# Second linear attention: denominators by column groups in one bank, one reciprocal, a 0/1 product that spreads it, and queries kept undecayed

## The chip, the cores and the metric

One Trainium2 chip, one of its cores. The metric is the device time of one execution in microseconds; lower is better. Everything is float32 but for the 0/1 comparison tiles of the router, which are bfloat16.

## The reference, cut to what matters

2048 tokens of width 512 run through two layers: a gated linear attention with a mixture of 16 experts, and then a non-causal linear attention with a layer that a router sends 256 of the 2048 tokens through. The change is in the linear attention of the second layer. Cut to that (16 heads of width 32, so 4 heads per 128 columns):

```python
Q = relu(x @ Wq.T + bq); K = relu(x @ Wk.T + bk); V = x @ Wv.T + bv      # heads of 32
decay = exp(-pos / n)
Q = Q * decay;  K = K * decay
KV = einsum('bhnd,bhne->bhde', K, V)          # 32x32 per head, over all tokens
Ksum = K.sum(axis=2)
Z = 1.0 / (einsum('bhnd,bhd->bhn', Q, Ksum) + 1e-6)
out = einsum('bhnd,bhde->bhne', Q, KV) * Z    # then @ Wo.T + bo, residual, layer norm, router score
```

With the token's own decay left out of Q, the ratio is the same if the 1e-6 is divided by that decay: Q·KV / (Q·Ksum + 1e-6·exp(pos/n)).

## The kernel before, in words

The program runs in blocks with a barrier of all engines between them: `gated_linear_attention`, `route_and_shared`, `experts`, `linear_attention_sums`, `linear_attention`, `selected_layer`. Tokens are taken in NB = 4 blocks of 512 (BW), each of BT = 4 tiles of 128 rows; features in KT = 4 groups of 128, each with 4 heads. `k.qt` holds the queries transposed: for each feature group m a 128 x 2048 tile.

`linear_attention_sums` (604 to 783 us of the trace) turns x, makes the queries (ScalarE writes relu into `k.qt`, line 1370), multiplies them by the decay on GpSimd (line 1346), makes the decayed keys, and sums x·k and k over all tokens. At its end `k.ksum` holds for each feature group m a 128x128 block matrix, with a head's key sum spread over the head's own 32 columns (line 1488), so that one product with the queries gives every row of a head that head's denominator.

`linear_attention` (783 to 925 us) has its order written out by hand, engine by engine, with semaphores. The class `Ring` gives out three PSUM banks (5, 6, 7) in the order of its list of tasks: TensorE waits until a task's bank has been drained by the task three places earlier, and readers wait until the ring's count says that their task is filled. For a block n of tokens:

- TensorE, `denominator(n, m)`: one product 128x128 by 128x512 per m, each into a bank of its own (16 in all). A float32 product appears in the trace as two MATMUL instructions.
- ScalarE, `guesses(n)`: copies the bank out with 1e-6 added, then Ln, then Exp(-x): a first guess of the reciprocal (16 times each, with table loads between Ln and Exp).
- GpSimd, `product_of`: den times guess; VectorE, `inverse`: (product - 2) times guess, one Newton step with its sign turned (the sign is taken back by scale=-1.0 on `kvo`, line 1698); then inverse times query into `out_t`, on VectorE for n < 2 and on GpSimd (`quotient`) for n >= 2.
- TensorE: `("out", n, i)` for the block's four tiles, four products each of `out_t` with `kvo` (line 1750).
- VectorE: `residual(n, i)` (lines 1794 to 1799) drains the bank, adds it to the rows and takes layer-norm statistics; then `shifts(n)` waits for GpSimd's rstd (lines 1628, 1629), ScalarE normalises (line 1647), `score(n)` (line 1830) makes the router scores, and `compare(n-1)` ranks scores against each other (lines 1843 to 1855), with TensorE's `spread` and `count`.
- GpSimd, `bases(n)` (line 1596): x plus normalised x into one of two tiles, which SyncE stores to the output (line 1581). A tile is used again only when its store has landed.
- SyncE, in this order for each n: store of the block's rows to `rows_kept` (line 1571, waits for the scores), at n = 2 also the first eight weight chunks of `selected_layer` (line 1577), then the four output stores. The chunks go over `k.xnt`, in which `den` and part of `guess` lie, and so wait for all sixteen `out_t`.

VectorE's order over the whole block is the loop at line 1861: in step n it takes residual(n-1, i) and inverse(n, i) in turns, then shifts(n-1), score(n-1), compare(n-2). After the last compare it picks the 256 tokens and writes their numbers (line 1913). The next block, `selected_layer`, begins when all five engines are through, SyncE's wait for the output stores included (line 1584), and first gathers the picked rows.

## Time and profile before

| | us |
|---|---|
| median of three runs | 1155.62 (1152.67 to 1158.43) |
| profiled execution, its own time | 1152.21 |
| its span | 1150.3 |
| TensorE busy, share of the span | 1039.8, 90% |
| VectorE / ScalarE / GpSimd busy | 481.7 / 297.6 / 240.9 |
| `linear_attention_sums` | 604.0 to 783.2 |
| `linear_attention` | 783.2 to 925.2 |
| `selected_layer` | 925.2 to 1150.3 |

PE is TensorE's matmul, PEld its weight load, DVE VectorE, ACT ScalarE, POOL GpSimd, SP SyncE; a q behind a name is the engine's queue. Times in the views are microseconds from the start of the span. PEclk is TensorE's granted clock as a share of 2.4 GHz. The blocks of the program are read off the first and last instructions of their lines. In the timeline, back-to-back instructions of one line are merged (x8 is eight of them), and the idle time before them stands in brackets with what ended it.

### The profile page before, as it was taken

The numbers are of one execution on the slowest core, as the hardware profiler recorded it, in microseconds if no ns is written. First come the engines' busy times: TensorE is split into PE (matmuls) and PEld (weight loads), VectorE is DVE, ScalarE is ACT, GpSimd is POOL, SyncE is SP. The second block draws the span as 40 slices with busy tenths as digits, with TensorE's granted clock in tenths as the row PEclk, the third lists the DMA queues.
The fourth block names the chain that finished last, engine by engine and source line by source line (L and its number), as shares of the span: only waits on it lengthen the run. The fifth ranks groups of instructions, "written<-read, shape, count | busy, mean of one in ns | idle before, by whom it ended". The sixth has DMA issues, their size and how long they took to land. (4 is left out here: it accounts for less than half of the span.)

```text
span 1150.3 us, 10888 instructions
## 1 busy us (share of the span) xinstructions
PE 1039.8 (90%) x3888; PEld 608.3 (53%) x3888; DVE 481.7 (42%) x980; ACT 297.6 (26%) x607; POOL 240.9 (21%) x280
## 2 busy tenths in 40 slices
PE   7799899999979999999979999997987449898998
PEld 3444444644367777777534444443333348675775
DVE  5585855556122222221054333114677826772001
ACT  2315233610001111111102111114843522442000
POOL 2212111003700000000037746422475320000000
PEclk9899999999989999999989999998988569998999
DMA  9700000302577776674243202000066834222440
GB/s 354 286 1 0 1 1 0 133 24 83 199 235 228 224 212 214 214 220 154 76 144 110 74 12 62 0 1 10 20 140 146 261 120 147 85 99 74 146 147 19
DMA packets 52854, 134.45 MB, mean 117 GB/s; under 512 B 5265, under 2 KB 21905, under 8 KB 49985
## 3 DMA queue, kind: packets, MB, share of 16 engines
q1 hardware_dynamic: 42640, 106.95, 29.7%
q0 software_dynamic: 5664, 18.35, 4.7%
q10 hardware_dynamic: 4496, 8.46, 1.9%
q8 instruction: 31, 0.51, 0.2%
q14 instruction: 23, 0.18, 0.0%
HBM read 95.73 MB, written 38.29 MB: 117 GB/s over the span
## 5 line engine op out<-in xcount | busy, mean ns | idle before, releaser
L746 PE MATMUL ps<-arena 128*128 128x256 f32 x640 | 142.5, 382 | 9.1 <-DVE arena L1205 9.1
L746 PEld LDWEIGHTS ps<-arena 128*128 128x128 f32 x640 | 122.4, 192 | 33.0 <-issue 16.8
L2151 PE MATMUL ps<-arena,xnt 128*128 128x256 f32 x448 | 101.6, 386 | 4.0 <-DVE arena L2298 2.8
L2151 PEld LDWEIGHTS ps<-arena,xnt 128*128 128x128 f32 x448 | 86.1, 194 | 19.4 <-issue 5.8
L1262 POOL DMA_INDIRECT arena<-expert_out,small x32 | 34.2, 1069 | 270.6 <-DMA expert_out<-arena 261.6
L1144 PE MATMUL ps<-arena 128*128 128x512 f32 (+1 forms) x192 | 86.7, 600 | 0.0
L1750 PE MATMUL ps<-arena 128*128 128x512 f32 x128 | 65.7, 658 | 12.3 <-DVE rows L1794 9.8
L1218 DVE TENSOR_TENSOR arena<-ps,arena 128x256 f32<-128x256 f32 x32 | 13.6, 425 | 138.3 <-ACT arena L1171 138.3
L746 PE MATMUL ps<-xnt,arena 128*128 128x512 f32 x160 | 69.7, 592 | 0.0
L463 PE MATMUL ps<-arena,xnt 128*128 128x512 f32 x128 | 58.3, 600 | 2.1 <-DVE arena L662 1.9
L455 PE MATMUL ps<-arena 128*128 128x512 f32 x128 | 57.3, 595 | 1.0 <-ACT arena L384 1.0
L1395 PE MATMUL ps<-arena,rows 128*128 128x512 f32 x128 | 57.4, 592 | 0.0
L1144 PEld LDWEIGHTS ps<-arena 128*128 128x128 f32 (+1 forms) x192 | 35.2, 189 | 41.5 <-issue 41.5
L1424 PE MATMUL ps<-xnt,arena 128*128 128x512 f32 x128 | 56.9, 592 | 0.0
L1418 PE MATMUL ps<-arena,xnt 128*128 128x512 f32 x128 | 55.6, 592 | 0.0
L1750 PEld LDWEIGHTS ps<-arena 128*128 128x128 f32 x128 | 25.7, 209 | 50.5 <-issue 27.1
L812 PE MATMUL ps<-arena 128*128 128x512 f32 (+1 forms) x96 | 45.7, 627 | 7.2 <-DVE arena L854 7.2
L746 PEld LDWEIGHTS ps<-xnt,arena 128*128 128x128 f32 x160 | 30.3, 190 | 37.4 <-issue 37.3
L1459 DVE TENSOR_TENSOR arena<-ps,arena 128x512 f32<-128x512 f32 x16 | 11.1, 691 | 92.0 <-PE ps L1424 91.9
L959 POOL DMA_INDIRECT expert_in<-rows,small x32 | 31.4, 981 | 67.9 <-DVEq L1009 58.4
L1171 ACT ACTIVATE arena<-ps 128x256 f32<-128x256 f32 x32 | 12.3, 384 | 116.8 <-PE ps L746 116.8
L463 PEld LDWEIGHTS ps<-arena,xnt 128*128 128x128 f32 x128 | 23.5, 190 | 35.9 <-issue 28.9
(326 smaller groups left out, 1528.0 us busy)
## 6 DMA issues: line engine op xcount, KB each, us to landing
xnt<-in_chunks_dram SPq DMA_DIRECT2D x48, 512.0 KB, 3.4
arena<-in_w_expert_dram SPq DMA_DIRECT2D x16, 1408.0 KB, 6.2
arena<-in_w_expert_dram SPq DMA_DIRECT2D x16, 768.0 KB, 5.3
rows_kept<-rows SPq DMA_DIRECT2D x4, 2052.0 KB, 12.5
expert_in<-arena SPq DMA_DIRECT2D x1, 8192.0 KB, 34.0
arena<-expert_in SPq DMA_DIRECT2D x64, 128.0 KB, 6.4
expert_out<-arena ACTq DMA_DIRECT2D x16, 512.0 KB, 6.6
out_dram<-arena SPq DMA_DIRECT2D x16, 256.0 KB, 2.0
```

The lines of the kernel that those rows point to most:

```text
L455: mm = pe.matmul(ps[:, i, :], ot[:, i % 2, j, :], w_og[:, j, :], start=False, stop=(j == KT - 1))
L463: pe.matmul(ps[:, i, :], xnt[n % 2][:, j, i * P:(i + 1) * P], w_ig[:, j, :], start=(j == 0), stop=False)
L746: mm = pe.matmul(out, w[:, j, lo:lo + P], x[:, j, :], start=(j == 0), stop=(j == KT - 1))
L812: mm = pe.matmul(k.ps[:, outer.bank(("down", n, i)), :], k.h_shared[n % 2][0:FROWS[m], m, i * P:(i + 1) * P], down[0:FROWS[m], m, :], star ...
L959: pool.indirect_dma_start(out=k.expert_in[:, :], out_offset=bass.IndirectOffsetOnAxis(ap=k.give[slot][:, t:t + 1], axis=0), in_=rows[:, t, ...
L1144: mm = pe.matmul(ps[:, down_bank[a], :], k.he[p][0:FROWS[m], m, a * P:(a + 1) * P], w[0:FROWS[m], m, :], start=(m == 0), stop=(m == FM - 1))
L1262: pool.indirect_dma_start(out=k.taken[q % 8], out_offset=None, in_=k.expert_out[:, :], in_offset=bass.IndirectOffsetOnAxis(ap=k.take[slot] ...
L1395: mm = pe.matmul(ps[:, j, :], rows[:, t, D + j * P:D + (j + 1) * P], kt[:, t % 2, :], start=(t == 0), stop=(t == NT - 1), skip_group_check ...
L1418: mm = pe.matmul(bank(("Q", n, m)), w_q[:, j, m * P:(m + 1) * P], xnt[n % 2][:, j, :], start=(j == 0), stop=(j == KT - 1))
L1424: mm = pe.matmul(bank(("K", n, i)), xnt[n % 2][:, j, i * P:(i + 1) * P], w_k[:, j, :], start=(j == 0), stop=(j == KT - 1))
L1750: mm = pe.matmul(bank(("out", n, i)), out_t[n % 2][:, m, i * P:(i + 1) * P], kvo[:, m, :], start=(m == 0), stop=(m == KT - 1))
L2151: mm = pe.matmul(bank((what, i))[:, hh * SEL:(hh + 1) * SEL], chunk(what, i)[:, j, hh * P:(hh + 1) * P], ht[:, j, :], start=(j == 0), stop ...
```

## The change

- `k.ksum` gets another form: for block n and feature group m, a 128x32 matrix whose column 4n+g holds the key sum of head g. Sixteen products with 32 columns each, four per column group of the array, add up in one PSUM bank: row 32m + 4n + g holds the denominators of head g of group m for the 512 tokens of block n.
- One add on VectorE (the 1e-6 divided by the decay, loaded as `eps_rows`), one reciprocal of the 128x512 tile. `spread_heads`, loaded, is 0/1; a product of its 32 rows of group m with those of the reciprocal gives the 128 rows of (n, m) (`inverses`, task "z"), and VectorE multiplies that bank by the queries into `out_t` (`quotient`).
- ScalarE's guesses, GpSimd's products and quotients and VectorE's Newton steps go, and so do the decay of the queries on GpSimd and the load of `decay_row` (1 MB, spread over 128 partitions).
- `den`, `guess` leave `k.xnt`; SyncE asks for the eight weight chunks behind the first store of rows (n = 0), no longer behind the third.

```diff
--- before.py
+++ after.py
...
@@ -1333,17 +1333,13 @@
...
                     x = rows[:, n * BT + i, 0:D]
                     pool.tensor_tensor(x, x, b_o, ALU.add)
-                for m in range(KT):
-                    pool.wait_ge(s["q_out"], n * KT + m + 1)
-                    q = k.qt[:, m, n * BW:(n + 1) * BW]
-                    pool.tensor_tensor(q, q, decay_row[:, n * BW:(n + 1) * BW], ALU.mult)
                 if n + 1 < NB:
                     norm_scale(k, pool, n + 1)
                 for i in range(BT):
...
@@ -1485,7 +1481,7 @@
             vk = bank(("vk",)).rearrange("p (a b) -> p a b", b=P)
             for g in range(4):
                 r = slice(g * DK, (g + 1) * DK)
-                dve.tensor_copy(k.ksum[r, :, r], ksum[r, :, :])
+                dve.tensor_copy(k.ksum[r, :, g:g + (NB - 1) * (DK + 4) + 1:DK + 4], ksum[r, :, 0:NB])
             ring.full(dve, ("vk",))
             for g in range(4):
                 r = slice(g * DK, (g + 1) * DK)
@@ -1501,9 +1497,8 @@
     put = Place(k.arena, k.attention_at, k.arena_size)
     out_t = [put(KT, BW) for _ in range(2)]
 
-    free = Place(k.xnt, 0, 3 * KT * D)
-    den = [free(KT, BW), free(KT, BW)]
-    guess, product, inv = [free(KT, BW), put(KT, BW)], put(2, BW), put(2, BW)
+    eps_rows, spread_heads = put(BW), put(NB, P)
+    den, inv = put(BW), put(BW)
     kvo, router, junk, diagonal, base = put(KT, D), put(D), put(D), put(BT, P), put(2, D)
     onehot = [put(SEL // 2).bitcast(BF16) for _ in range(4)]
     number = put(NT).bitcast(BF16).rearrange("p (a b) -> p a b", b=2)
@@ -1539,15 +1534,15 @@
     higher, ahead = tiny(NT, PARTS), tiny(NT)
 
     tasks = []
-    tasks += [("den", 0, m) for m in range(KT)] + [("kvo", m) for m in range(KT)]
-
-    after = {(0, 0): [(1, 0), (1, 1)], (0, 1): [(1, 2), (1, 3)], (0, 2): [(2, 0), (2, 1)], (0, 3): [(2, 2), (2, 3)]}
-    after.update({(1, i): [(3, i)] for i in range(BT)})
+    tasks += [("den",)] + [("kvo", m) for m in range(KT)] + [("z", 0, m) for m in range(KT)]
+
     for n in range(NB):
         for i in range(BT):
-            tasks += [("out", n, i)] + [("den", *which) for which in after.get((n, i), [])]
+            tasks.append(("out", n, i))
...
@@ -1564,14 +1559,15 @@
 
         @block.sync
         def _(sp):
+            sp.dma_start(eps_rows, io["eps_rows"]).then_inc(s["rows_in"], 16)
+            sp.dma_start(spread_heads, io["spread_heads"]).then_inc(s["rows_in"], 16)
             sp.dma_start(router, io["w_router"].partition_broadcast(P)).then_inc(s["router_in"], 16)
             for n in range(NB):
                 sp.wait_ge(s["score_out"], (n + 1) * BT)
                 sp.wait_ge(s["rms_out"], n + 1)
                 sp.dma_start(k.kept.rearrange("(t p) d -> p t d", p=P)[:, n * BT:(n + 1) * BT, :],
                              rows[:, n * BT:(n + 1) * BT, :]).then_inc(k.rows_stored, 16)
-                if n == NB - 2:
-                    sp.wait_ge(s["out_t"], NB * KT)
+                if n == 0:
                     sp.wait_ge(s["kvo_out"], KT)
                     for i in range(SLOTS):
                         sp.dma_start(k.xnt[:, i * CH:(i + 1) * CH], io["chunks"][i]).then_inc(k.chunk_in[i], 16)
@@ -1596,33 +1592,7 @@
                     pool.tensor_tensor(base[:, t % 2, :], rows[:, t, 0:D], rows[:, t, D:2 * D],
                                        ALU.add).then_inc(s["base_out"], 1)
 
-            def product_of(n, m):
...
-                                   ALU.mult).then_inc(s["product_out"], 1)
-
-            def quotient(n, m):
...
-                                   ALU.mult).then_inc(s["out_t"], 1)
-
...
-                if n < 2:
-
-                    for m in range(KT):
-                        product_of(n, m)
-                elif n < NB:
-                    product_of(n, 0)
-                    for m in range(1, KT):
-                        product_of(n, m)
-                        quotient(n, m - 1)
-                    quotient(n, KT - 1)
...
-            def guesses(n):
-
-                for m in range(KT):
...
-                    act.activation(den[n % 2][:, m, :], bank(("den", n, m)), ACT.Copy,
...
-                    act.activation(guess[n % 2][:, m, :], den[n % 2][:, m, :], ACT.Ln).then_inc(s["ln_out"], 1)
-                for m in range(KT):
-                    act.wait_ge(s["ln_out"], n * KT + m + 1)
-                    act.activation(guess[n % 2][:, m, :], guess[n % 2][:, m, :], ACT.Exp,
...
-            guesses(0)
...
+                act.activation(kvo[:, m, :], bank(("kvo", m)), ACT.Copy).then_inc(s["kvo_out"], 1)
...
-            guesses(1)
             for n in range(NB):
-                if n + 2 < NB:
-                    guesses(n + 2)
...
-            def denominator(n, m):
-                ring.free(pe, ("den", n, m))
-                pe.matmul(bank(("den", n, m)), k.ksum[:, m, :], k.qt[:, m, n * BW:(n + 1) * BW],
-                          start=True, stop=True).then_inc(ring.filled, 1)
-
-            for m in range(KT):
-                denominator(0, m)
+            def inverses(n, m):
+
+                g = slice(m * DK, (m + 1) * DK)
+                ring.free(pe, ("z", n, m))
+                pe.matmul(bank(("z", n, m)), spread_heads[g, n, :], inv[g, :], start=True,
+                          stop=True).then_inc(ring.filled, 1)
+
+            for n in range(NB):
+                for m in range(KT):
+                    mm = pe.matmul(bank(("den",))[m * DK:(m + 1) * DK, :], k.ksum[:, m, n * DK:(n + 1) * DK],
+                                   k.qt[:, m, n * BW:(n + 1) * BW], start=(n == 0), stop=(n == NB - 1),
+                                   skip_group_check=True)
+            mm.then_inc(ring.filled, 1)
...
+            pe.wait_ge(s["inverse_out"], 1)
+            pe.wait_ge(s["rows_in"], 16 * 2)
+            for m in range(KT):
+                inverses(0, m)
...
-                    for which in after.get((n, i), []):
-                        denominator(*which)
+                    if n + 1 < NB and i % 2 == 0:
+                        inverses(n + 1, i)
+                        inverses(n + 1, i + 1)
...
-            def inverse(n, m):
...
-                dve.scalar_tensor_tensor(inv[:, q % 2, :], product[:, q % 2, :], -2.0, guess[n % 2][:, m, :],
-                                         ALU.add, ALU.mult).then_inc(s["inverse_out"], 1)
-                if n < 2:
-                    dve.wait_ge(s["inverse_out"], q + 1)
-                    dve.tensor_tensor(out_t[n % 2][:, m, :], inv[:, q % 2, :], k.qt[:, m, n * BW:(n + 1) * BW],
-                                      ALU.mult).then_inc(s["out_t"], 1)
+            def quotient(n, m):
+
+                ring.full(dve, ("z", n, m))
+                if n >= 2:
+                    ring.full(dve, ("out", n - 2, BT - 1))
+                dve.tensor_tensor(out_t[n % 2][:, m, :], bank(("z", n, m)), k.qt[:, m, n * BW:(n + 1) * BW],
+                                  ALU.mult).then_inc(s["out_t"], 1)
+                dve.wait_ge(s["out_t"], n * KT + m + 1)
+                dve.sem_inc(ring.empty(("z", n, m)), 1)
 
             def shifts(n):
 
@@ -1856,23 +1812,21 @@
                                               rows[:, u, 2 * D:2 * D + 1], c(k, "earlier"), ALU.is_equal,
                                               ALU.mult, accum_out=higher[:, u, 0:1]))
 
+            dve.wait_ge(s["rows_in"], 16 * 2)
+            ring.full(dve, ("den",))
+            dve.tensor_tensor(den, bank(("den",)), eps_rows, ALU.add).then_inc(s["den_out"], 1)
+            dve.wait_ge(s["den_out"], 1)
+            dve.sem_inc(ring.empty(("den",)), 1)
+            dve.reciprocal(inv, den).then_inc(s["inverse_out"], 1)
             done(dve.memset(higher, 0.0))
             done(dve.memset(one, 1.0))
...
+                for i in range(BT):
+                    if n:
+                        residual(n - 1, i)
+                    if n < NB and i % 2 == 0:
+                        quotient(n, i)
+                        quotient(n, i + 1)
                 if n:
                     shifts(n - 1)
...
@@ -2429,7 +2383,13 @@
     for n in "kvo":
         out[f"b_{n}"] = f[f"L1_attn_b{n}"]
     out["b_q"] = np.ascontiguousarray(f["L1_attn_bq"].reshape(KT, P).T)
-    out["decay_row"] = np.exp(-np.arange(T, dtype=np.float32) / np.float32(T))
+    eps, heads = np.ones((KT, DK, BW), np.float32), np.zeros((KT, DK, NB, P), np.float32)
+    for n in range(NB):
+        here = np.arange(n * BW, (n + 1) * BW, dtype=np.float32)
+        eps[:, 4 * n:4 * n + 4, :] = np.float32(1e-6) * np.exp(here / np.float32(T))
+        for h in range(4):
+            heads[:, 4 * n + h, n, h * DK:(h + 1) * DK] = 1
+    out["eps_rows"], out["spread_heads"] = eps.reshape(P, BW), heads.reshape(P, NB, P)
     out["w_router"] = f["L1_ffn_w_router"]
```

## Rows read from the trace of the kernel before

**Rows 1.** Stretches: us, busy PE, PEld, DVE, ACT, POOL (instructions), PEclk, DMA share, GB/s.

```profile
604.00:783.20 179.20, 177.34 (x496) 85.22 (x497) 53.64 (x86) 32.00 (x50) 89.92 (x81) 1.00 0.14 41
783.20:925.20 142.00, 100.05 (x356) 45.70 (x356) 97.61 (x229) 73.08 (x128) 67.17 (x65) 0.82 0.45 121
```

**Rows 2.** DVE's timeline in the attention block: start, us, what.

```profile
803.78 0.69 DVE L1794 TENSOR_TENSOR rows<-ps,rows 128x512 f32<-128x512 f32 x1 [1.22 <-PE ps L1750]
...
824.68 0.16 DVE L1819 SCALAR_TENSOR_TENSOR small<-small 128x4 f32<-128x4 f32 x1
...
831.55 0.69 DVE L1794 TENSOR_TENSOR rows<-ps,rows 128x512 f32<-128x512 f32 x1
...
842.74 0.67 DVE L1809 SCALAR_TENSOR_TENSOR arena<-arena,xnt 128x512 f32<-128x512 f32 x1
...
853.44 0.34 DVE L1855 SCALAR_TENSOR_TENSOR arena<-ps,rows,con 128x128 f32<-128x128 f32 x1
...
857.13 0.69 DVE L1794 TENSOR_TENSOR rows<-ps,rows 128x512 f32<-128x512 f32 x1
...
867.07 0.67 DVE L1809 SCALAR_TENSOR_TENSOR arena<-arena 128x512 f32<-128x512 f32 x1
...
877.54 0.34 DVE L1855 SCALAR_TENSOR_TENSOR arena<-ps,rows,con 128x128 f32<-128x128 f32 x1
...
889.53 0.18 DVE L1799 BATCH_NORM_AGGREGATE small<-small 128x2 f32<-128x6 f32 x1
...
891.12 0.16 DVE L1819 SCALAR_TENSOR_TENSOR small<-small 128x4 f32<-128x4 f32 x1 [1.41 <-POOL small L1629]
892.17 0.69 DVE L1830 CUSTOM_DVE_ANT_0 arena<-rows,arena 128x512 f32<-128x512 f32 x1 [0.88 <-ACT rows L1647]
...
921.24 0.32 DVE L1913 CAST small<-small 128x2 uint32<-128x2 f32 x1
```

**Rows 3.** The end of the block on POOL and on SP's queue (timelines).

```profile
919.38 3.37 POOL L1596 TENSOR_TENSOR arena<-rows 128x512 f32<-128x512 f32 x2 [10.68 <-DMA out_dram<-arena]
...
879.72 6.93 SPq L1577 DMA_DIRECT2D xnt<-in_chunks_dram  x8
...
905.57 0.38 SPq L1571 DMA_DIRECT2D rows_kept<-rows  x1
```

**Rows 4.** DMA issues, 783 to 925 us: KB each, median us to landing.

```profile
rows_kept<-rows SPq DMA_DIRECT2D x4, 2052.0 KB, 12.5
out_dram<-arena SPq DMA_DIRECT2D x16, 256.0 KB, 2.0
...
arena<-in_w_router_dram SPq DMA_DIRECT2D x1, 256.0 KB, 3.3
```

**Rows 5.** PE's timeline, first block: products by column groups (L470) and row groups (L482).

```profile
41.00 1.07 PE L470 MATMUL ps<-arena 128*32 128x512 f32 x8
...
46.88 1.14 PE L482 MATMUL ps<-arena,xnt 32*128 32x512 f32 x8
```

**Rows 6.** PE's timeline in the attention block.

```profile
808.74 1.88 PE L1732 MATMUL ps<-arena 128*128 128x512 f32 x4
...
842.73 10.46 PE L1750 MATMUL ps<-arena 128*128 128x512 f32 x24
857.88 6.16 PE L1750 MATMUL ps<-arena 128*128 128x512 f32 x8 [4.68 <-DVE rows L1794]
```

**Rows 7.** Two DVE operations: a reciprocal by shape; the score's ns min/median/max.

```profile
L631 DVE RECIPROCAL xnt<-xnt 128x512 f32<-128x512 f32 x4 | 13.4, 3354 | 0.1
...
L1830 DVE CUSTOM_DVE_ANT_0 arena<-rows,arena x16: 691/1525/1830, 827.1 to 896.7; 128x512 f32<-128x512 f32 x16
```

**Rows 8.** Short stretches for the clock, columns as in rows 1.

```profile
853.00:855.00 2.00, 0.20 (x1) 0.00 (x0) 1.93 (x9) 0.40 (x1) 1.59 (x2) 1.00 0.35 131
855.00:857.00 2.00, 0.00 (x0) 0.00 (x0) 1.92 (x10) 0.00 (x0) 2.00 (x2) 0.76 0.76 287
...
863.00:865.00 2.00, 2.00 (x18) 1.49 (x16) 1.93 (x4) 0.00 (x0) 2.00 (x2) 1.00 0.91 236
```

More of the change, by code:

```diff
@@ L1106, in _ @@
                 sp.wait_ge(k.y_stored[p], 16 * (NE // 2))
-            for to, what in ((k.b_k, "b_k"), (k.b_v, "b_v"), (k.b_o, "b_o"), (k.decay_row, "decay_row")):
+            for to, what in ((k.b_k, "b_k"), (k.b_v, "b_v"), (k.b_o, "b_o")):
                 sp.dma_start(to, io[what].partition_broadcast(P)).then_inc(k.combined["biases_in"], 16)
@@ L1335, in _ @@
                 if n == 0:
-                    pool.wait_ge(s["biases_in"], 16 * 5)
+                    pool.wait_ge(s["biases_in"], 16 * 4)
                 if n + 1 < NB:
@@ L1366, in _ @@
                 if n == 0:
-                    act.wait_ge(s["biases_in"], 16 * 5)
+                    act.wait_ge(s["biases_in"], 16 * 4)
                 for m in range(KT):
@@ L1692, in compare @@
                                    accum_out=higher[:, u, part:part + 1]).then_inc(compared_out["act"], 1)
-            guesses(0)
             for m in range(KT):
                 ring.full(act, ("kvo", m))
-                act.activation(kvo[:, m, :], bank(("kvo", m)), ACT.Copy, scale=-1.0).then_inc(s["kvo_out"], 1)
+                act.activation(kvo[:, m, :], bank(("kvo", m)), ACT.Copy).then_inc(s["kvo_out"], 1)
                 act.wait_ge(s["kvo_out"], m + 1)
                 act.sem_inc(ring.empty(("kvo", m)), 1)
-            guesses(1)
             for n in range(NB):
-                if n + 2 < NB:
-                    guesses(n + 2)
                 norm(n)
@@ L1752, in _ @@
                     mm.then_inc(ring.filled, 1)
-                    for which in after.get((n, i), []):
-                        denominator(*which)
+                    if n + 1 < NB and i % 2 == 0:
+                        inverses(n + 1, i)
+                        inverses(n + 1, i + 1)
                 if n >= 1:
```

45 lines of the change are left out of this document (5 added, 40 removed).

## The prediction

> **What bounds the kernel now.** I read the stretches first. While the queries are made, TensorE is busy 177.3 of 179.2 us, so nothing that another engine gives up there moves the end. In the attention block it is busy 100.1 of 142.0 us at a mean clock of 0.82, and VectorE 97.6 [rows 1]. So the change is worth what it takes from that block.
>
> The order of time on VectorE says where the block's time goes [rows 2]; each row there begins a leg. The first bank of outputs is read at 803.8, 20.6 us after the block began. Then come: the reading of block 0's outputs, laced with the Newton steps of block 1 (to 824.7), the norm and scores (to 831.6), the outputs of block 1 (to 843.4), scores (to 853.4), compare (to 857.1), outputs of block 2 (to 867.7), scores (to 877.5), compare (to 881.2), outputs of block 3 (to 889.7), then 31.9 us of scores, compares and selection, to 921.6. VectorE's last instruction is not the block's end, though. GpSimd got a free tile for its last two sums only at 919.4, because the output stores before it sat behind the last store of rows, asked for at 905.6 [rows 3] and 12.5 us on its way; their own stores take 2.0 us [rows 4]. That tail ends the block at 925.1, 3.5 us behind VectorE.
>
> **The change, leg by leg.**
>
> Before the block: the decay product of the queries (GpSimd), the 1 MB load and the smaller copies into the key sums all lie beside a TensorE that is full [rows 1]: nothing. If that cover were gone, the GpSimd products would still not be waited for, since their only reader is the next block. Bounds: 0 and 2 us (the idle time of TensorE there).
>
> Leg 1, block start to the first output. Two 128x512 products take 4 instructions, 1.88 us with the tail, 1.72 without [rows 6]: 0.86 us each. Sixteen denominators in a row would take 13.8 us. But four products with 32 columns, one per column group, took 1.07 us together, and four of 32 rows each, one per row group, 1.14 [rows 5]: the groups run beside each other. So 16 products take 4 x 1.0 = 4 us and end at 787.2. The new wait of VectorE, for the two loads, lies ahead of all its work (only memsets are behind it): a 256 KB load landed in 3.3 us [rows 4], the second is issued 0.4 us later, so about 787.2 too. Add 0.7, reciprocal 3.35 [rows 7]: 791.3. Meanwhile `kvo` runs on TensorE and ScalarE, done at about 791. The first products "z" are ready at 792.3; four multiplications by the queries at 0.7, the last one late because its product shares a bank with the first: 795.3. TensorE's last product of output 0 is through at 796.7, against 803.8. **Gain 7.1.** Bounds: with groups one after another the add would begin at 797.7 instead of 787.2, gain -3.4; without any clock or load trouble no more than 7.5. I take 7.1, as the rows have just these shapes.
>
> The Trainium skill (VectorE: DVE Perf Modes, "First, the fixed hardware budget") says that the reciprocal runs iterative-divide steps with a repeat count of 8; at the clock that the skill gives the engine that would be an estimated 4.3 us for 512 elements and leg 1 would gain 6.2. The trace's four reciprocals of this very shape took 3.35 us, and the sum goes by them.
>
> Leg 2, outputs of block 0. Before: 803.8 to 824.7, 20.9 us. After, TensorE paces it: three outputs at 3.43 (24 instructions in 10.46 us, less the 0.17 tail, are three [rows 6]), two pairs of z at 1.05 (the 1.14 for a set of four is the nearest row), and the last bank's 1.6 us on VectorE: 14.0. **Gain 6.9**; if a pair does not overlap, 5.5.
>
> Leg 3, norm and scores of block 0. Before 6.9 us, since ScalarE was still in its guesses. After: statistics to shift 1.4 (889.71 to 891.12), to the first score 1.05 (892.17) [rows 2], four scores at 0.85, as no GpSimd tensor work meets them and the score's shortest is 0.69 against a median of 1.53 [rows 7]: 5.9. **Gain 1.0.**
>
> Leg 4, outputs of block 1. Before 11.9: all denominators were done by then and the three banks ran ahead, so VectorE paced it. Here is the cost of the change. The z tasks now sit in the ring: when VectorE comes to output (1,0), the banks hold (1,0), z(2,0), z(2,1), and output (1,1) can't start until VectorE has drained (1,0). TensorE stands idle some 3.7 us first and then does three outputs and a pair with VectorE waiting: 0.7 + 10.3 + 1.05 + 1.6 = 13.7. After an idle stretch its clock falls: work stopped at about 853.2, the clock fell within the next 4 us (mean 0.76 in 855 to 857), and was full again in 863 to 865 [rows 8]; the output in between took 6.16 instead of 3.6 us [rows 6], +2.6. So 16.3. **Loss 4.4**; bounds 1.8 (clock holds) and 13.1 (clock low for all 11.3 us of product work).
>
> Leg 5, scores of block 1: before 10.0; after 1.4 + 1.05 + about 4.6 (two of four scores meet GpSimd's `bases(0)`, whose third tile then waits for a store): 7.1. **Gain 2.9**, 1.8 if all four meet it. Compare 3.7, as before.
>
> Leg 6, outputs of block 2: before 10.6, after 16.3 by the working of leg 4; the idle stretch before it is 8.5 us, so the low clock is sure. **Loss 5.7.**
>
> Leg 7, scores of block 2: before 9.8, after 8.5 (GpSimd's quotients no longer stand before rstd; the scores themselves as before, 6.0). **Gain 1.3.**
>
> Leg 8, outputs of block 3: no z tasks, three outputs run ahead in both. Before 8.5 with a slow output (3,3) after 4.8 us idle; after, the idle stretch is 3.0 us, on the edge: **gain 1.3**, between 0 and 2.6.
>
> Sum at VectorE's end: 7.1 + 6.9 + 1.0 - 4.4 + 2.9 - 5.7 + 1.3 + 1.3 = 10.4, so 911.2.
>
> The tail. SyncE issues eight chunk loads (6.9 us of its queue [rows 3]) behind the first store of rows, now at about 817; those 6 MB take some 22 us (879.3 to 902 before), and queued behind them are the stores of block 0, which GpSimd needs before its third sum. That is over at about 844, and GpSimd's next rstd is due at about 861: 17 us of cover; beyond that every us would count. With the chunks gone from the end, `bases(2)` and the last store of rows go out at about 889, the last sums are stored by 908, and VectorE's 911 ends the block. **Gain 3.5.** What is late next is VectorE's own chain. Bound from below: 0, if stores still come last.
>
> Total 13.9 with the tail; for semaphore hops in the new chain product - multiply - drain, 16 times some 0.05 to 0.1 us between the rows of a timeline, I take off 1: **13 us**. Against the profiled execution (1152.2 = span 1150.3 + 1.9) that gives 1139.2. The median of the runs shown lies 3.4 us above the profiled one, so I forecast 1155.6 - 13 = 1142.6.
>
> **Rivals.**
> (a) *Groups run one after another*, so the change does not do what it says: leg 1 loses 10.5, the pairs 0.7 x 6 = 4.2: 1157.3. The rows of 1.07 and 1.14 us speak against it; for it only that they are sets of four, not of sixteen adding up in one bank. Chance 0.04.
> (b) *Half the gain is given back.* The clock stays low longer in legs 4 and 6 (half of the bound, +4.3 each), or stores still end the block (+3.5), or the start runs at the low clock (+2.6): two of these together give 1149 to 1151. For it: after the gap in [rows 8] the clock took 6 us to return, and TensorE now waits in every leg. Chance 0.14.
> (c) *Slower: the clock never recovers while VectorE and TensorE take turns.* Three outputs and two z sets in legs 2, 4 and 6 all at half speed cost 11.3 + 8.7 + 8.7 = 28.7 more: 1171. Half of the time at the low clock is lost, so it decides once these legs spend 26 us more at it than is counted above. Against it: after 857.9 unbroken work brought the clock back within 6 us, and each of these legs has about 11 us of nearly unbroken work. The Trainium skill (TensorE: Matmul & The Clock Gate, "A second HAM failure mode: psum-queue depth-cycling") describes just this, TensorE idling briefly between groups as banks cycle and the clock swinging between its levels; the trace bears it out for the long gaps alone. Chance 0.03.
> (d) *Slower or same: the early chunk stream holds the stores of block 0 past 861*, so rstd, and with it everything behind, is late, us for us. To undo the gain it has to be late by 30 us. Chance 0.01.
> The forecast has 0.78.
>
> **How the numbers follow.** What a measurement of this kernel can tell from no change is about 0.5%, 5.8 us. Faster by more: the forecast and a third of (b), 0.83; within 0.5%: the rest of (b) and (a), 0.13; slower: (c) and (d), 0.04. Low end 1137: the clock holds in legs 4 and 8 (3.9 less) and the hops cost nothing (1 less), with 0.7 for the spread of the runs. High end 1151: (b).
>
> **What would show it.** Denominators: 32 instructions of 128*32 in about 4 us; reciprocal 3.35; first output read at about 796.7, second block's at 816.6. Two outputs after each gap at 6.2 and 3.4 us. Score rows of block 0 at 0.69. Chunk loads issued at about 817, last output store no later than VectorE's last instruction, the block 13 us shorter, and both other blocks unchanged. It is wrong if z pairs take over 1.5 us, if the clock stays at half for whole legs, or if the block's end still follows a store.

## The result, and the profile after the change

The changed kernel takes 1142.01 us (median of 7 runs, 1138.39 to 1146.59), the kernel before on the same chip 1152.67 us (7 runs, 1148.71 to 1158.43). The ratio of the two sets of runs is 0.992 with a 95% interval of 0.9897 to 0.9943, so 0.8% faster; the medians lie 10.7 us (0.9%) apart. The forecast was 1142.6 us, and the range 1137 to 1151.

The two profiled executions lie 13.8 us apart (own times 1152.2 and 1138.4, spans 1150.3 and 1136.6), which looks like the 13 us of the forecast. It isn't made of the same parts. Cut at the first instructions of each block, and once more at TensorE's first product of line 812 (the shared expert's second half, ahead of the sums), the spans differ in three places:

| part of the span | before | after | gain | forecast |
|---|---|---|---|---|
| start to the product of line 812 | 584.8 | 581.6 | 3.2 | 0 |
| from there to the sums | 19.3 | 15.6 | 3.8 | 0 |
| sums | 179.0 | 179.0 | 0 | 0 |
| attention | 142.1 | 135.0 | 7.1 | 13 |
| what follows | 225.0 | 225.3 | -0.3 | 0 |

The first row is chance. The program is the same there, and most of the difference is one row: eight products of line 508 near the start took 6.12 us before and 3.67 after, and between 4.71 and 5.92 in the twelve other profiled executions. In those twelve, of either kind of kernel, the first row lies between 580.9 and 587.1 us. Without that row of the table 10.6 us are left, and the medians differ by 10.7.

The stretches of after, to be read against [rows 1] (columns as there):

```profile
597.20:776.20 179.00, 177.34 (x496) 85.20 (x496) 51.12 (x86) 32.00 (x50) 70.25 (x65) 1.00 0.14 41
776.20:911.20 135.00, 95.86 (x388) 43.68 (x388) 88.05 (x223) 35.65 (x72) 32.76 (x41) 0.81 0.49 131
```

In the sums GpSimd gave up 19.7 us of work and nothing moved, as foreseen. In the attention block TensorE lost 4.2 us, VectorE 9.6, ScalarE 37.4 and GpSimd 34.4 us of work, and the block 7.1 us of time.

The start of the block on VectorE (timeline: start, us, what, and the idle time before it with what ended it):

```profile
781.03 0.69 DVE L1817 TENSOR_TENSOR arena<-ps,arena 128x512 f32<-128x512 f32 x1 [5.05 <-DMA arena<-in_spread_heads_dram]
781.86 3.35 DVE L1820 RECIPROCAL arena<-arena 128x512 f32<-128x512 f32 x1
...
786.50 3.21 DVE L1767 TENSOR_TENSOR arena<-ps,arena 128x512 f32<-128x512 f32 x4 [1.06 <-PE ps L1682]
793.74 0.69 DVE L1753 TENSOR_TENSOR rows<-ps,rows 128x512 f32<-128x512 f32 x1 [4.04 <-PE ps L1708]
```

The add waits for the second small load, not for the products. After the last of four multiplications (789.71) the output still needs 4 us. TensorE's timeline of the block tells why, and where it stands idle later:

```profile
776.28 3.64 PE L1687 MATMUL ps<-arena 128*32 128x512 f32 x32 [1.53 <-PEq L1321]
779.86 3.96 PE L1695 MATMUL ps<-xnt,arena 128*128 128x512 f32 x8
785.27 1.13 PE L1682 MATMUL ps<-arena 32*128 32x512 f32 x6 [1.46 <-DVE arena L1820]
787.30 1.38 PE L1682 MATMUL ps<-arena 32*128 32x512 f32 x2 [0.90 <-DVEq L1770]
788.61 5.09 PE L1708 MATMUL ps<-arena 128*128 128x512 f32 x8
793.64 1.13 PE L1682 MATMUL ps<-arena 32*128 32x512 f32 x4
794.69 7.13 PE L1708 MATMUL ps<-arena 128*128 128x512 f32 x16
...
814.67 8.83 PE L1708 MATMUL ps<-arena 128*128 128x512 f32 x16 [3.66 <-DVE rows L1753]
...
841.83 9.22 PE L1708 MATMUL ps<-arena 128*128 128x512 f32 x16 [8.26 <-DVE rows L1753]
...
870.33 5.19 PE L1708 MATMUL ps<-arena 128*128 128x512 f32 x8 [3.17 <-DVE rows L1753]
```

L1687 are the sixteen denominators (32 instructions, two to a product), L1695 `kvo`, L1682 the "z" products, L1708 the outputs. One output takes 3.67 us or less at the full clock and two in a row 7.13; the first one took 5.09, and the pairs behind the gaps of 3.66 and 8.26 us took 8.83 and 9.22.

The end of the block on GpSimd and on SyncE's queue, against [rows 3]:

```profile
900.64 2.48 POOL L1592 TENSOR_TENSOR arena<-rows 128x512 f32<-128x512 f32 x2 [10.15 <-DMA out_dram<-arena]
```

and on the queue:

```profile
814.47 6.71 SPq L1573 DMA_DIRECT2D xnt<-in_chunks_dram  x8
...
887.36 0.38 SPq L1568 DMA_DIRECT2D rows_kept<-rows  x1
888.64 14.84 SPq L1577 DMA_DIRECT2D out_dram<-arena  x4
911.27 0.82 SPq L1957 DMA_DIRECT2D small<-in_ln_dram  x2
```

GpSimd's last two sums begin 10 us ahead of VectorE's end (910.77), no longer 2 us ahead of it, and the next block begins 0.5 us behind VectorE, against 3.7 before.

Ahead of the sums VectorE waits for gathered expert rows. Its timeline in the kernel before:

```profile
585.50 1.54 DVE L1281 SCALAR_TENSOR_TENSOR rows<-arena,small,rows 128x512 f32<-128x512 f32 x2 [5.21 <-DMA arena<-expert_out,small]
```

TensorE's there, which waits for VectorE:

```profile
591.99 11.15 PE L812 MATMUL ps<-arena 96*128 96x512 f32 x20 [5.20 <-DVE arena L854]
```

The same two in the kernel after, VectorE first:

```profile
579.17 1.54 DVE L1281 SCALAR_TENSOR_TENSOR rows<-arena,small,rows 128x512 f32<-128x512 f32 x2 [2.05 <-DMA arena<-expert_out,small]
```

and TensorE:

```profile
585.66 10.55 PE L812 MATMUL ps<-arena 96*128 96x512 f32 x20 [2.04 <-DVE arena L854]
```

The legs of the prediction, cut at the same instructions in both traces:

| leg | before | after | gain | forecast |
|---|---|---|---|---|
| 1, to the first output read | 20.6 | 17.5 | 3.1 | 7.1 |
| 2, outputs of block 0 | 20.9 | 14.4 | 6.5 | 6.9 |
| 3, norm, scores | 6.9 | 5.7 | 1.1 | 1.0 |
| 4, outputs of block 1 | 11.9 | 15.9 | -4.1 | -4.4 |
| 5, scores | 10.0 | 7.5 | 2.5 | 2.9 |
| 6, outputs of block 2 | 10.6 | 16.3 | -5.7 | -5.7 |
| 7, scores | 9.8 | 8.5 | 1.3 | 1.3 |
| 8, outputs of block 3 | 8.5 | 7.6 | 0.9 | 1.3 |
| scores, compares, selection to VectorE's end | 31.9 | 33.6 | -1.7 | 0 |
| from there to the next block | 3.7 | 0.5 | 3.2 | 3.5 |

(The two compares of 3.7 us between them didn't change. The hops, priced at 1 us apart, are inside the legs.)

### The profile page after: what moved, and what is told of

Same layout as the page of the kernel before. It is cut to its first block and busy times, and to the rows that moved or that the text cites. A ratio compares the mean times of both kernels' runs of the same rounds, so it can differ in the third digit from the quotient of the medians.

```text
span 1136.6 us, 10816 instructions
## 1 busy us (share of the span) xinstructions
PE 1029.5 (91%) x3920; PEld 603.0 (53%) x3920; DVE 469.6 (41%) x974; ACT 259.5 (23%) x551; POOL 186.9 (16%) x240
## 5 line engine op out<-in xcount | busy, mean ns | idle before, releaser
L1708 PE MATMUL ps<-arena 128*128 128x512 f32 x128 | 64.2, 657 | 15.1 <-DVE rows L1753 15.1
L1708 PEld LDWEIGHTS ps<-arena 128*128 128x128 f32 x128 | 26.1, 211 | 51.5 <-issue 30.9
L746 PEld LDWEIGHTS ps<-xnt,arena 128*128 128x128 f32 x160 | 30.3, 190 | 37.4 <-issue 37.3
L1420 PEld LDWEIGHTS ps<-xnt,arena 128*128 128x128 f32 x128 | 24.3, 190 | 30.6 <-issue 30.6
```

The costliest lines, as they stand in the source:

```text
L746: mm = pe.matmul(out, w[:, j, lo:lo + P], x[:, j, :], start=(j == 0), stop=(j == KT - 1))
L1420: mm = pe.matmul(bank(("K", n, i)), xnt[n % 2][:, j, i * P:(i + 1) * P], w_k[:, j, :], start=(j == 0), stop=(j == KT - 1))
L1708: mm = pe.matmul(bank(("out", n, i)), out_t[n % 2][:, m, i * P:(i + 1) * P], kvo[:, m, :], start=(m == 0), stop=(m == KT - 1))
```

## The experiments

The theory after the result: the block's mechanism is as forecast, with leg 1 too cheap; the 3.8 us ahead of the sums are the removed 1 MB load. Its rival: that all that lies outside the attention block is chance, and the low cost of legs 4 and 6 something other than the ring. The ratios below are to runs of the kernel before on the same chip, and the experiments lie on three chips: the median before was 1155.68 us beside the repeat, the load put back, the late chunks and the changed kernel with four banks; 1151.51 beside the load moved, the kernel before with four banks, five banks and the early tables; 1155.06 beside the late load, the late biases and the last two kernels. Between chips only ratios are compared. Edits are against the changed kernel unless said otherwise, and cut to the lines that matter (`...` for what is left out).

**The changed kernel once more.**

> The changed kernel as it is, beside its variants on one chip. Two profiled executions differed by 13.7 us: 7.0 inside the attention block (142.0 to 135.0), 3.8 between 584.8 and 604.3 us, ahead of it, and 3.2 in the first 17 us of the span, where the program is the same. Theory A: the first two belong to the change and the last is chance, so the kernel is 10.7 us faster than before, ratio 0.991. Rival: all 13.7 belong to it (0.988); or the part ahead of the block is chance too, and only 7 us belong to it (0.994).

1142.63 us (1138.88 to 1146.95), ratio 0.9903 [0.9875, 0.9931]. The block takes 135.1 us and leg 1 17.45; VectorE's wait for the gathered rows is 1.87. These repeat. The block behind it took 228.6 instead of 225.3 us, so that part wanders by 3 us.

**The 1 MB load back, its product with the queries left out.**

```diff
-            for to, what in ((k.b_k, "b_k"), (k.b_v, "b_v"), (k.b_o, "b_o")):
+            for to, what in ((k.b_k, "b_k"), (k.b_v, "b_v"), (k.b_o, "b_o"), (k.decay_row, "decay_row")):
                 sp.dma_start(to, io[what].partition_broadcast(P)).then_inc(k.combined["biases_in"], 16)
...
```

> The changed kernel with the 1 MB load of the decay row put back where it was, behind the three bias loads; nobody reads it. Theory A: the load shares the DMA engines with the gathers of expert rows that GpSimd issues at the same moment; VectorE waits for the first gather 5.2 us as before instead of 2.05, the second half of the shared expert on TensorE starts 3.2 us later and partly at the low clock, and the block ahead of the attention sums is 3.5 to 3.8 us longer: 3.5 us slower than the changed kernel. Rival: the gather's landing varies by itself, the wait stays at 2 us and the time stays.

1147.69 us (1144.44 to 1154.47), ratio 0.994 [0.9919, 0.9961]; 5.1 us above the run of the changed kernel beside it. The waits of before are back, on VectorE's timeline

```profile
585.03 1.54 DVE L1281 SCALAR_TENSOR_TENSOR rows<-arena,small,rows 128x512 f32<-128x512 f32 x2 [5.30 <-DMA arena<-expert_out,small]
```

and on TensorE's:

```profile
591.51 11.07 PE L812 MATMUL ps<-arena 96*128 96x512 f32 x20 [5.29 <-DVE arena L854]
```

So is the gathers' landing time. The DMA issues of this kernel between 570 and 600 us, the median us to landing last:

```profile
arena<-expert_out,small POOLq DMA_INDIRECT x8, 6.2
arena<-in_decay_row_dram SPq DMA_DIRECT2D x1, 1024.0 KB, 7.9
```

and the gathers in the kernel after (the ninth belongs to the next block; the median of the eight is the same):

```profile
arena<-expert_out,small POOLq DMA_INDIRECT x9, 3.9
```

The load shared the DMA engines with the gathers of the expert rows, which VectorE needs before it can hand on what TensorE waits for: in the ten us of the gathers the engines' mean busy share was 1.02 with the load (577 to 587 us of this kernel), and 0.78 without (574 to 584 of the kernel after). The 3.8 us are the load's. The stretch from the product of line 812 to the sums took 19.3 to 19.4 us in all three profiled executions with the load beside the gathers (before, this one, and the kernel before with four banks), and 15.3 to 15.7 in the ten where it is gone or moved and the biases stayed.

**The load moved in the kernel before.** If the load costs 4 to 5 us, a kernel that only moves it should gain them. In a first kernel (edit against the kernel before) it goes to SyncE's next block, with a semaphore of its own. In a second, whose edit stands here, it also waits there for the eight gathers to land and stands behind the load of `Wo`; the first lacks those two lines and sends it ahead of that load. In both GpSimd waits for it before its first use.

```diff
+            for i in range(8):
+                sp.wait_ge(k.taken_in[i], 32)
+            sp.dma_start(k.decay_row, io["decay_row"].partition_broadcast(P)).then_inc(s["decay_in"], 16)
...
```

> The kernel before, with nothing changed but the place of the 1 MB load of the decay row: it is asked for in the next block, where TensorE is full for 179 us, and GpSimd waits for it ahead of its first use. Theory A: the gathers land 3.2 us earlier, VectorE's wait for the first falls from 5.2 to 2 us and the kernel is 3.5 to 5 us faster than before, all of it ahead of the attention sums. Rival: the gain comes only with the rest of the change, and nothing moves.

> The kernel before, with nothing changed but the 1 MB decay load: asked for in the next block behind the load of Wo and only once the eight gathers of that block have landed. With the load merely moved to the front of that block, VectorE's wait ahead of the attention sums did fall from 5.2 to 2.1 us, but there it held up the next gathers: VectorE got them 9.8 us late and TensorE waited 2.5 us for a key tile, and the kernel was no faster. Theory A': the load costs wherever it meets gathers that somebody waits for; out of the way of both it gives 3.5 to 4 us against the kernel before, attention sums begun 4.5 us earlier at the same length of 179 us. Rival: a shift ahead of the sums is always given back by them, and the time stays as before.

Neither shows a gain of 4 to 5 us. Moved: 1153.37 us (1149.08 to 1155.4), ratio 1.000 [0.9981, 1.0018]. Late: 1153.06 (1149.56 to 1158.69), ratio 0.9978 [0.9956, 1.0001]. In both the early wait is gone (2.09 and 2.16 us). In the first one the load met the next gathers instead: VectorE waited 9.82 us for them, TensorE 2.45 us, and the sums took 182.0 us. In the second TensorE began the sums behind 2.53 us of idle time instead of 1.20, and at a clock that was low for part of the first 11 us. Its timeline:

```profile
587.97 8.86 PE L812 MATMUL ps<-arena 96*128 96x512 f32 x20 [2.15 <-DVE arena L854]
599.36 2.47 PE L1413 MATMUL ps<-con,rows 128*128 128x128 f32 x16 [2.53 <-PEq L1089]
601.62 15.10 PE L1423 MATMUL ps<-arena,xnt 128*128 128x512 f32 x32
```

Stretches of the same kernel, columns as in [rows 1]:

```profile
599.20:610.00 10.80, 10.64 (x33) 5.98 (x34) 3.49 (x6) 2.98 (x6) 8.80 (x10) 0.84 0.73 227
```

The 32 products of the queries took 13.90 us in the first of the two kernels, where the clock held. The sums took 181.0, and the attention block 145.3, with its stores 6 us behind VectorE. So the load costs what was measured where it meets the gathers, but in the old kernel what is saved there was given back, at another place each time. The attention block of those two is 1.7 and 3.2 us longer than before: both lost 1.7 in leg 4 (13.5 against 11.9, VectorE waiting for two outputs), and the second another 2.4 behind VectorE's end. Why leg 4 grew was not settled.

**The biases behind the gathers too.** The three loads of `b_k`, `b_v` and `b_o` are sent after the gathers have landed, `b_q` alone before.

```diff
+            for i in range(8):
+                sp.wait_ge(k.taken_in[i], 32)
+            for to, what in ((k.b_o, "b_o"), (k.b_k, "b_k"), (k.b_v, "b_v")):
+                sp.dma_start(to, io[what].partition_broadcast(P)).then_inc(k.combined["biases_in"], 16)
...
```

> The changed kernel with the three bias loads (0.77 MB) taken out of the way of the first gathers in the same manner, asked for in the next block once its gathers have landed, the Wo load behind them. Theory A: VectorE's remaining wait of 2.0 us for the first gather falls to about 0.7 and TensorE's 2.0 us with it: 1.3 to 1.9 us faster than the changed kernel, attention sums still 179 us. Rival: the gather has its own 3 us from issue to landing and the wait stays; or the biases now come too late for the first key tile, and TensorE waits in the sums.

1141.8 us (1139.64 to 1149.98), ratio 0.9899 [0.9863, 0.9936], not to be told from the changed kernel. VectorE's first wait fell from 2.05 to 0.28 us, but it waited 0.77 and 0.60 us for later gathers, and TensorE's wait fell only from 2.04 to 1.57. The stretch ahead of the sums took 14.8 us instead of 15.6, and the sums gave back more: 181.1 instead of 179.0. As with the late load they began behind 2.53 us of idle time of TensorE, at a mean clock of 0.88 over their first 14.4 us. The biases were late for VectorE's first key tile (it waited for `b_v` until 620.66), but TensorE waited only 0.16 us for that.

**The chunk loads late again.**

```diff
-                if n == 0:
+                if n == NB - 2:
                     sp.wait_ge(s["kvo_out"], KT)
```

> The changed kernel with the eight chunk loads asked for behind the third store of rows again, as before the change. Theory D (the prediction's tail): the last stores of outputs come behind the chunks and the last store of rows again, and the block ends 3 to 3.5 us after VectorE's last instruction instead of 0.3 us: 3 us slower than the changed kernel, VectorE's chain unchanged. Rival: stores are early anyway because they are no longer behind the other work, and nothing changes.

1147.0 us (1144.49 to 1150.2), ratio 0.9935 [0.9911, 0.996]: 4.4 us over the changed kernel. VectorE ends the block 133.1 us after its start, earlier than after (134.5), since its last leg (scores, compares, selection) took 31.7 us instead of 33.6; but the next block begins 6.1 us behind that. SyncE's queue:

```profile
873.81 6.96 SPq L1573 DMA_DIRECT2D xnt<-in_chunks_dram  x8
887.60 14.48 SPq L1577 DMA_DIRECT2D out_dram<-arena  x4
902.18 0.38 SPq L1568 DMA_DIRECT2D rows_kept<-rows  x1
903.94 14.63 SPq L1577 DMA_DIRECT2D out_dram<-arena  x4
920.74 0.82 SPq L1957 DMA_DIRECT2D small<-in_ln_dram  x2
```

The last stores come after VectorE's end at 914.66, the tail of [rows 3] and more. The move of the chunks is worth 4.1 us in the block (139.2 against 135.1): 5.6 at its end, less the 1.9 that VectorE's last leg lost by it; leg 1 differs by 0.4.

**One more bank in the ring, in both kernels.** Bank 3 joins banks 5, 6 and 7.

```diff
-    ring = Ring(k.sem, "attention", [5, 6, 7], tasks)
+    ring = Ring(k.sem, "attention", [5, 6, 7, 3], tasks)
...
```

> The changed kernel with a ring of four banks (5, 6, 7, 3) in the attention block instead of three. Theory B: the changed kernel loses 4 us in the outputs of block 1 and 5.7 us in those of block 2 because the spread inverses occupy the ring and TensorE can't run ahead while VectorE makes scores. With a fourth bank one more output (3.43 us) is ready when VectorE returns: block 1's leg falls from 15.9 to 10.3 us (the idle stretch before it shrinks to 0.3 us, so the clock holds), block 2's from 16.3 to 12.9, block 3's from 7.6 to 6.2; attention block 9 to 10 us shorter. Rival C: it is the spread products themselves or VectorE's multiplications that cost this, VectorE's chain being the limit: then a bank more gives under 2 us.

> The kernel before, with a ring of four banks in the attention block. Theory B says that the fourth bank pays where spread products sit in the ring beside the outputs. Before, the denominators of blocks 2 and 3 were all made early, three outputs ran ahead, and VectorE paced the outputs of blocks 1 and 2; a fourth bank can only spare the wait for the last output of block 3 (8.5 to 6.2 us) and part of the waits of TensorE for banks in block 0: 2 to 4 us faster. Rival C': three banks were simply too few in both kernels, and it gains 8 us or more here too.

Changed kernel with four banks: 1129.74 us (1124.51 to 1134.34), ratio 0.9788 [0.9759, 0.9817]; the block takes 121.8 us, 13.3 less. Kernel before with four: 1151.49 (1149.45 to 1157.92), ratio 0.9997 [0.9975, 1.002]; block 141.35. TensorE in the changed kernel with four:

```profile
786.64 1.14 PE L1682 MATMUL ps<-arena 32*128 32x512 f32 x8 [1.53 <-DVE arena L1820]
788.72 3.67 PE L1708 MATMUL ps<-arena 128*128 128x512 f32 x8 [0.94 <-DVEq L1770]
...
809.63 7.44 PE L1708 MATMUL ps<-arena 128*128 128x512 f32 x16
...
835.41 6.28 PE L1708 MATMUL ps<-arena 128*128 128x512 f32 x8 [4.64 <-DVE rows L1753]
```

In block 1 two outputs now lie ready when VectorE comes for them, and there is no gap: leg 4 takes 10.8 us instead of 15.9. In block 2 one slow output is left, leg 6 takes 13.4 instead of 16.3. Legs 1, 7 and 8 gain 2.9, 1.0 and 1.4. In the kernel before the fourth bank took 0.9 us off leg 4, nothing off leg 6 and 2.3 off leg 8, and leg 1 and the last leg took 1.3 and 1.1 longer. So in legs 4 and 6 the ring was the bound with the z tasks in it (8.1 us given back) and hardly without them (0.9); leg 8, which has no z tasks, gained in both kernels.

**Two more banks.** Bank 2 also, which the comparison counts use from block 2 on, so TensorE there waits until the ring's last use of it is drained.

> The changed kernel with a ring of five banks (5, 6, 7, 3, 2); TensorE waits for bank 2 to be drained before it spreads block 2's scores there. Four banks took 13.3 us off the attention block: 2.8 in its first leg, 5.1 in the outputs of block 1, 2.9 in those of block 2, 1.4 in those of block 3. Theory B: with one more output ahead, block 1's and block 2's outputs are paced by VectorE's own work, 4 residuals at 1.55 and 4 multiplications at 0.73, 9.2 us each: 1.5 us off the leg of block 1, 4 off that of block 2 (13.4 with four banks), nothing else: 5.5 us faster than with four banks. Rival: the low clock after the idle stretch still paces block 2 and the gain is under 2 us.

1125.78 us (1122.51 to 1127.07), ratio 0.9755 [0.9725, 0.9785]. The block takes 121.7 us, no less than with four banks (121.8), where 5.5 us less were expected. Legs 4 and 6 take 10.5 us each, leg 8 6.2, which is 3.2 less than with four banks; but VectorE's last leg is 34.5 against 33.6 and leg 1 16.9 against 14.6, because its first output fell to the low clock:

```profile
787.96 1.14 PE L1684 MATMUL ps<-arena 32*128 32x512 f32 x8 [2.13 <-DVE arena L1822]
790.02 5.37 PE L1710 MATMUL ps<-arena 128*128 128x512 f32 x8 [0.93 <-DVE arena L1769]
```

**The two small tables loaded in the block before,** with the three-bank ring, and then with five banks.

```diff
+            sp.dma_start(k.eps_rows, io["eps_rows"]).then_inc(k.tables_in, 16)
+            sp.dma_start(k.spread_heads, io["spread_heads"]).then_inc(k.tables_in, 16)
...
```

> The changed kernel with eps_rows and spread_heads loaded in the block before, into space that nothing else uses. VectorE's first add waited for the second load until 4.8 us after the block's start; the denominators' bank was full at 3.7. Theory E: the add begins 1.1 us earlier and so does everything behind it: 1 us faster, first output read at 16.4 instead of 17.5 us after the block's start. Rival F: the leg is held by the low clock that follows TensorE's idle stretch during the reciprocal; a shorter stretch lets it fall later and the first output also gains 2.5 us, 3.5 in all; or it falls all the same and the 1.1 us are eaten by an output that runs slower from its start.

> Five banks and the two tables loaded a block ahead, together. Five banks alone took the attention block from 135.1 to 121.7 us with a first leg of 16.9 us at the low clock; the tables let the add begin 1.1 to 1.6 us earlier. Theory E: 120.5 us, first output read 15.5 to 16.4 us after the block's start, 1 us faster than five banks. Rival: the clock falls at another moment and decides alone; between 14 (it holds) and 17.

Three banks: 1140.77 us (1139.25 to 1145.29), ratio 0.9901 [0.9876, 0.9926], which can't be told from the changed kernel. The add begins 3.8 us after the block's start instead of 4.8, now on the products, and the first output is read at 16.6 instead of 17.5. Five banks: 1125.11 us (1122.98 to 1125.64), ratio 0.9729 [0.9701, 0.9758], block 119.2 us, the first output read at 13.8:

```profile
783.49 1.14 PE L1686 MATMUL ps<-arena 32*128 32x512 f32 x8 [0.74 <-DVE arena L1824]
785.55 3.67 PE L1712 MATMUL ps<-arena 128*128 128x512 f32 x8 [0.93 <-DVE arena L1771]
```

The end is again a store: VectorE ends at 890.9, the next block begins at 894.6.

**Two products nobody reads, to bridge the gaps of leg 1.** On top of the last kernel, TensorE does one unread product before it waits for the reciprocal and one behind the four z products.

```diff
+            filler(1)
             pe.wait_ge(s["inverse_out"], 1)
...
+            filler(1)
             pe.wait_ge(s["kvo_out"], KT)
```

> The same with two products of 128x512 that nobody reads, into a bank that is not in use yet: one before TensorE waits for the reciprocal, one before it waits for the first multiplied queries; they fill its two idle stretches (0.7 and 0.9 us). Theory F: the first output takes 5.1 to 5.4 us instead of 3.7 because these stretches and the short products around them let the clock fall; with them filled the clock holds, the first output is read at 14.0 us and the block is 1.5 to 2 us shorter than without. Rival: the clock falls all the same, since the products by row groups count for little, and the fillers cost their 0.2 us.

1122.48 us (1121.19 to 1128.39), ratio 0.9709 [0.9681, 0.9738]. The first output took 3.67 us, but it did so without the filler too, and the block took 119.3 us against 119.2, not 1.5 to 2 less; the intervals of the two kernels overlap, so whether a filler holds the clock stays open. These last two kernels are 2.7 and 2.9% faster than before, the best of the study.

## Why the prediction was right, and where it was not

**Right: the groups run beside each other.** The denominators took 3.64 us (forecast 4), a z pair a pitch of 1.05 us from its 1.13 (forecast 1.05), the reciprocal 3.35. The rival (a) is out. Leg 2 ran as priced, 0.4 us short.

**Right: the ring is what the change costs.** Legs 4 and 6 lost 4.1 and 5.7 us against 4.4 and 5.7. The control tells it from other causes: a fourth bank gives 8.1 us back in these two legs where z tasks stand in the ring and 0.9 where they don't. The two parts of the cost were off against each other: the pairs behind the gaps took 8.83 and 9.22 us where two outputs take 7.13, so the low clock cost 1.7 and 2.1 us and not 2.6, and the lost lookahead 2.4 and 3.6 instead of 1.8 and 3.1.

**Right: the tail.** 3.2 us of 3.5, and undoing that one step costs the block 4.1 us. Neither (b)'s late stores nor (d) came: GpSimd's third tile waited 1.50 us, with nothing behind it due.

**Wrong: leg 1, 3.1 us instead of 7.1.** The step that failed is the sum to 796.7, that is 13.5 us behind the block's start. Its pieces can be set beside the kernel with early tables and five banks, whose first output is read at 13.8, 0.3 us of hops above the forecast. The way from there to the 17.5 of after:

- The second load landed in 4.4 us, not 3.3, and VectorE's add began 1.0 us later than with the tables already there (4.8 against 3.8). The step "so about 787.2 too" took the landing of a single load for one of three that were issued together.
- z(0,3) shares a bank with z(0,0), and on TensorE it stands ahead of output (0,0). The prediction let only the multiplication wait; in the trace the output itself began 1.0 us later than with five banks, where they share none (11.15 us behind the block's start with three banks and early tables, 10.13 with five).
- The clock was low for the first output: 5.40 us with three banks and early tables against 3.67 with five, 1.7 us (5.09 in the kernel after). The prediction had named it ("or the start runs at the low clock") and put it into a rival instead of weighing it in leg 1, where TensorE has three gaps (1.53, 1.46 and 0.90 us) within 13 us. It was low there in six of the ten profiled executions of kernels with the new leg 1 (5.0 to 5.4 us), and full in four (3.7).

With the 0.3 of the hops these make the 4.0 us.

**Wrong: nothing lost at the selection.** The tail of 31.9 us became 33.6. Three of the four scores of block 3 met GpSimd's `bases` where it had been two, since the third tile no longer waited for a late store; the scores took 6.0 us instead of 5.1. And one operation of 0.17 us took 1.17, until GpSimd's last sum was through (VectorE's timeline of after):

```profile
901.99 1.17 DVE L1844 TENSOR_SCALAR small<-small 128x16 f32<-128x16 f32 x1
```

That sum is in the row at 900.64 shown above, which ends at 903.1. The late sums of before had kept out of VectorE's way; the price of moving them up was not on the list. The run with the chunks late bears this out: the sums come at 915.73 there, behind VectorE's end, the last leg takes 31.7 us, and the same operation 0.17 us again:

```profile
906.89 0.17 DVE L1844 TENSOR_SCALAR small<-small 128x16 f32<-128x16 f32 x1
```

The Trainium skill (SBUF — State Buffer, "SBUF: two separate sides") says that a VectorE operation with two inputs in SBUF and a GpSimd operation that reads SBUF take turns on a shared pair of ports, each for a whole instruction. The trace agrees: the score has two inputs in SBUF and takes 0.69 us alone and up to 1.81 beside a sum. The operation of 128x16 has one such input; the section also names operations in a two-port mode, and no run here shows whether this one ran in it.

**Wrong: the edits ahead of the block at nothing.** The step said that the 1 MB load lies beside a TensorE that is full [rows 1]. That view begins at 604, and the load was issued at 577.52, ahead of it, where TensorE waited 5.20 us. Putting only the load back costs 3.8 us in that stretch and 5.1 in the medians, over the bound of 2. It made good two thirds of what the block fell short: 7.1 + 3.8 = 10.9 against 13.

So the median was met more closely than the argument deserved. The block gained 5.9 us less than forecast, a term priced at zero gave 3.8 back, and the 1142.6 was worked out from the median of 1155.6, while the kernel before came to 1152.7 in the runs beside the changed one. The gain was 10.7 us (by the interval of the ratio, 6.6 to 11.9), not 13.

**The rival of clock trouble.** (c) fell: every long leg came back to the full clock while VectorE and TensorE took turns. The short fall is real: the stretches of after for leg 1, for leg 4 and for leg 6 (columns as in [rows 1]):

```profile
776.20:793.70 17.50, 15.06 (x58) 5.14 (x58) 6.96 (x8) 2.39 (x4) 0.21 (x1) 0.90 0.15 46
...
814.60:829.90 15.30, 15.23 (x39) 6.87 (x40) 8.15 (x16) 0.00 (x0) 0.00 (x0) 0.89 1.03 269
841.80:857.40 15.60, 15.57 (x44) 7.17 (x45) 8.13 (x15) 0.00 (x0) 0.00 (x0) 0.86 0.65 132
```

The page that the prediction weighed (the Trainium skill, TensorE: Matmul & The Clock Gate, "A second HAM failure mode: psum-queue depth-cycling") blames bank cycling for a clock that swings between its levels. Here the fourth bank took the gap of leg 4 away and the slow outputs with it (two in 7.44 us), while leg 6 kept a gap of 4.64 us and an output of 6.28, which fits; in leg 2, where the same banks cycle without long gaps, TensorE kept 1.00.

Two sums of the rivals have slips that change nothing here. In (a) sixteen products of 13.8 us end at 797.0, not 797.7, so leg 1 would have lost 9.8. In (c) leg 2 has two pairs of z, 12.4 us of work and not 11.3.

## What to carry to other kernels

Tasks put into a bank ring cost lookahead at the places where the consumer is away: count how many finished outputs lie ready when it comes back, and try one more bank in the same edit, since here it was worth more than the change itself (13.3 us of the block against 7.1). Before a load is priced at nothing, look at what is in the DMA queues at the moment when it is issued, not at the block it is meant for. When a helper engine's late work is moved up, ask whom it will now meet.

## What the runs showed of the hardware

The clock of leg 1 wandered between executions with nearly the same gaps. Told by TensorE's idle time before the z products and before the next step, and what the first output took: 1.46 and 0.90 us, 5.09 us (the kernel after); 1.46 and 0.90, 3.70 (biases behind the gathers); 0.74 and 0.90, 5.40 (early tables); 0.74 and 0.93, 3.67 (five banks, early tables); 1.53 and 0.94, 3.67 (four banks); 2.13 and 0.93, 5.37 (five banks). No gap in these rows separates the two outcomes. Why the clock falls in one and holds in the other stays open.

A plain 1 MB load beside indirect gathers raised the gathers' median landing from 3.9 to 6.2 us. In the ten us of the gathers it filled the DMA engines, at a mean busy share of 1.02 against 0.78 without it. The load was not what anybody waited for; the gathers beside it were.
